# Value projections of the last layer's attention grouped by four head pairs, and its loop written out

**Profiler page.** One profiled execution on the slowest core, in us unless ns is written; L12 is line 12 of the kernel. 1 busy time (PEld: TensorE's weight loads), 2 busy tenths in 40 slices (PEclk: granted clock), 3 DMA queues, 4 the chain that ended last, 5 costly groups with the idle time before them and its releaser, 6 DMA issues. The chain is left out here.

```text
span 1821.8 us, 29866 instructions
## 1 busy us (share of the span) xinstructions
PE 1309.9 (72%) x9162; PEld 711.4 (39%) x9162; DVE 1204.6 (66%) x2854; ACT 772.7 (42%) x1812; POOL 513.1 (28%) x431
## 2 busy tenths in 40 slices
PE   2357871277756566645785987867999999998997
PEld 2135650222722222321224842224555555555433
DVE  4677877622389999858772557766666666666423
ACT  0015540012323233125782258834666666666232
POOL 0545558040076666313551016521000000000000
PEclk9999995589989899857897989888999999999998
DMA  5141101111631220053223523101010000100100
GB/s 182 55 186 36 30 25 40 45 48 29 212 113 74 69 79 36 12 159 65 69 53 102 151 67 65 40 16 61 20 27 17 27 24 15 27 19 21 41 1 23
DMA packets 105243, 108.48 MB, mean 60 GB/s; under 512 B 16007, under 2 KB 85159, under 8 KB 104423
## 3 DMA queue, kind: packets, MB, share of 16 engines
q1 hardware_dynamic: 97991, 92.76, 17.3%
q0 software_dynamic: 7168, 14.69, 2.8%
HBM read 67.42 MB, written 31.59 MB: 54 GB/s over the span
## 5 line engine op out<-in xcount | busy, mean ns | idle before, releaser
L741 DVE TENSOR_REDUCE negmax<-ps 128x1 f32<-128x1024 f32 (+7 forms) x256 | 184.1, 749 | 65.4 <-PE ps L664 37.9
L707 ACT ACTIVATE probs<-ps,negmax 128x1024 f32<-128x1024 f32 (+7 forms) x256 | 187.7, 739 | 40.9 <-DVE negmax L741 40.4
L1774 ACT ACTIVATE probs<-masked,negmax 128x256 f32<-128x256 f32 (+1 forms) x256 | 143.9, 562 | 135.1 <-DVE negmax L1840 130.1
L1276 POOL TENSOR_TENSOR drive<-du,b_spread 128x1024 f32<-128x1024 f32 x64 | 150.3, 2352 | 175.1 <-DMA b_spread<-b_rows 107.9
L1226 PE MATMUL ps<-read,ident 128*128 128x512 f32 x256 | 128.5, 625 | 49.1 <-DVE read L1302 49.1
L664 PE MATMUL ps<-Q,K 128*128 128x512 bf16 (+3 forms) x384 | 121.1, 373 | 53.2 <-ACT probs L707 40.2
L1298 DVE TENSOR_TENSOR_SCAN state<-ps,drive 128x1024 f32<-128x1024 f32 x64 | 146.3, 2286 | 5.4 <-POOL drive L1276 5.4
L1702 PE MATMUL ps<-ident,probs 128*128 128x128 f32 x640 | 121.2, 287 | 31.0 <-ACT farT L1782 30.5
L1261 ACT ACTIVATE ps<-delta,A 128x1024 f32<-128x1024 f32 x64 | 71.6, 1118 | 163.9 <-DVE state L1298 163.8
L804 POOL MEMSET combT<- 128x2048 bf16 x1 | 1.8, 1805 | 457.2 <-POOLq L1582 457.2
L1840 DVE CUSTOM_DVE_ANT_0 masked<-ps,mask 128x256 f32<-128x256 f32 (+1 forms) x256 | 121.8, 476 | 1.2 <-PE ps L1689 1.2
(11 more groups left out here) (321 smaller groups left out, 2799.0 us busy)
## 6 DMA issues: line engine op xcount, KB each, us to landing
b_spread<-b_rows SPq DMA_DIRECT2D x32, 512.0 KB, 3.5
dispatch<-zero_rows SPq DMA_DIRECT2D x17, 512.0 KB, 7.2
xb<-dispatch SPq DMA_DIRECT2D x34, 256.0 KB, 3.2
results<-yo SPq DMA_DIRECT2D x34, 256.0 KB, 2.4
w<-in_L_w SPq DMA_DIRECT2D x32, 256.0 KB, 3.8
VR<-V SPq DMA_DIRECT2D x256, 32.0 KB, 1.9
qk_parts<-parts SPq DMA_DIRECT2D x8, 384.0 KB, 2.7
Q<-qk_parts SPq DMA_DIRECT2D x48, 64.0 KB
```

Of the source, the lines that this page charges most:

```text
L707: nc.scalar.activation(probs[:, u % PR, jt * P:T], src, ACT.Exp, bias=negmax[:, u % PR:u % PR + 1], accum_out=total[:, u % PR:u % PR + 1]) ...
L741: nc.vector.tensor_reduce(negmax[:, u % PR:u % PR + 1], src, AX.X, ALU.max, negate=True).then_inc(mx, 1)
L1276: nc.gpsimd.tensor_tensor(drive[:, n % 2, k, :], t.du[:, k, b * T:(b + 1) * T], bsp[:, n % RING, :], ALU.mult).then_inc(drived, 1)
L1774: nc.scalar.activation(probs[qt % 2][h][:, 0:m], masked[h][:, 0:m], ACT.Exp, bias=negmax[:, u:u + 1], scale=-1.0, accum_out=total[:, u:u + ...
```

**Starting point.**

- Time, median of 3 runs: 1827.74 us (1824.66 to 1828.13)
- Profiled execution: 1823.6 us, span 1821.8 us, mean granted TensorE clock 0.908
- TensorE busy: 1309.9 us, 72% of the span
- VectorE busy: 1204.6 us, 66%
- ScalarE busy: 772.7 us, 42%
- Stretch 1350 to 1400 us (inside this attention): TensorE 46.66 of 50 us, VectorE 33.08, ScalarE 30.89, granted clock 1.00

**Reference program.**

```python
pos = jnp.arange(seq_len); seg = pos // 64
local = seg[None, :] == seg[:, None]
diff = jnp.abs(pos[None, :] - pos[:, None])
allowed = local | ((diff > 0) & (diff % 4 == 0) & (diff <= 4 * 64))
q = (x @ w_q).reshape(B, S, H, Dh)      # k and v alike
scores = jnp.einsum('bqhd,bkhd->bhqk', q, k) * Dh ** (-0.5) + mask
attn = jax.nn.softmax(scores, axis=-1)
out = jnp.einsum('bhqk,bkhd->bqhd', attn, v).reshape(B, S, H * Dh)
return out @ w_o
```

**Change tried.** The value weights of all eight pairs are loaded once, into wv. One product of 512 columns now projects the values of four pairs for one tile of tokens, and V keeps all four. These products stand ahead of the first unit (row 0 of the first four pairs, eight products) and, two to a slot, in slots 4 to 7 of units 0, 7 and 8; the other units project only queries and keys. The permuted activations are kept in the branch's buffer instead of a tile of their own. The loop over pairs is replaced by all 128 slots written out, on TensorE, ScalarE and VectorE (the last not shown, it is the same edit).

```diff
@@ dilated_attention: tiles
+    GROUP = 4
     with s.ctx:
-        w = s.sb("w3", [P, 3, P])
+        w = s.sb("w3", [P, 2, P])
+        wv = s.sb("wv3", [P, PAIRS, P])
         mask = s.sb("mask3", [P, KT, WIDE])
-        xr = s.sb("xnT_by_residue", [P, NT])
+        xr = g.branchT
...
-        V = [s.sb(f"V3_{b}", [P, KT, P]) for b in range(B)]
+        V = [s.sb(f"V3_{b}", [P, KT, GROUP, P]) for b in range(B)]
...
-        PROJ = [(which, c) for which in "qkv" for c in range(2)]
+        def values_in(n, i):
+
+            if i < KT - 4 or n % (2 * GROUP) not in (0, 2 * GROUP - 1) or n == B * PAIRS - 1:
+                return []
+            b = 1 if n % (2 * GROUP) == 0 else 0
+            group = (n + 1) // (2 * GROUP)
+            return [(b, group, kt, (2 * group + b) * KT + kt) for kt in (2 * (i - KT + 4), 2 * (i - KT + 4) + 1)]
+
+        PROJ = [(which, c) for which in "qk" for c in range(2)]
         NPROJ = len(PROJ)
-        IN_SLOT = [[0], [1], [2], [3], [4], [5], [], []]
+        IN_SLOT = [[0], [1], [2], [3], [], [], [], []]
@@ SyncE
             def regroup(n, b):
 
-                sp.wait_ge(copied, n * NPROJ + NPROJ)
-                if not isinstance(n, int) or n >= 2:
+                sp.wait_ge(vcopied, (n // (2 * GROUP) * 2 + b + 1) * KT)
+                if n >= 2:
                     sp.wait_ge(av, n * KT - KT)
                 for r in range(STRIDE):
                     for t in range(STRIDE):
                         sp.dma_start(VR[b][RES * t:RES * (t + 1), :, r, :],
-                                     V[b][RES * r:RES * (r + 1), t:KT:STRIDE, :]).then_inc(regrouped[b], 16)
+                                     V[b][RES * r:RES * (r + 1), t:KT:STRIDE, n // B % GROUP, :]).then_inc(regrouped[b], 16)
 
-            sp.dma_start(w[:], W["wqkv"][0]).then_inc(wloaded, 16)
+            sp.dma_start(w[:], W["wqkv"][0][:, 0:2, :]).then_inc(wloaded, 16)
+            sp.dma_start(wv[:], W["wqkv"].rearrange("h p k n -> p h k n")[:, :, 2, :]).then_inc(vweights, 16)
             sp.dma_start(mask[:], W["mask"]).then_inc(const, 16)
@@ TensorE
-                if which in "qk":
-                    a = b * T + c * CH
-                    mm = nc.tensor.matmul(ps[:, bank, :], w[:, "qk".index(which), :], xr[:, a:a + CH], start=True, stop=True)
-                else:
-                    for k in range(4):
-                        rows = xr[:, b * T + (4 * c + k) * P:b * T + (4 * c + k + 1) * P]
-                        mm = nc.tensor.matmul(ps[:, bank, k * P:(k + 1) * P], rows, w[:, 2, :], start=True, stop=True)
-                mm.then_inc(projected, 1)
+                a = b * T + c * CH
+                nc.tensor.matmul(ps[:, bank, :], w[:, "qk".index(which), :], xr[:, a:a + CH], start=True, stop=True).then_inc(projected, 1)
+
+            def project_values(b, group, kt, bank):
+                four = wv[:, group * GROUP:(group + 1) * GROUP, :].rearrange("p h n -> p (h n)")
+                nc.tensor.matmul(ps[:, bank, :], xr[:, b * T + kt * P:b * T + (kt + 1) * P], four,
+                                 start=True, stop=True).then_inc(vprojected, 1)
 
             def scores(n, b, qt):
                 u = 2 * qt
                 if qt == 0:
                     pe.wait_ge(copied, n * NPROJ + NPROJ)
+                    pe.wait_ge(vcopied, (n // (2 * GROUP) * 2 + b + 1) * KT)
...
                     for j in IN_SLOT[i]:
                         pe.wait_ge(copied, (n + 1) * NPROJ + max(j - 1, 0))
+                        if j == 0 and n > 0 and values_in(n - 1, KT - 1):
+                            pe.wait_ge(vcopied, values_in(n - 1, KT - 1)[-1][3] + 1)
                         project(n + 1, 1 - b, j, PB + j % 2)
+                for row, group, kt, at in values_in(n, i):
+                    if kt < 2:
+                        pe.wait_ge(copied, (n + 2) * NPROJ)
+                    else:
+                        pe.wait_ge(vcopied, at - 1)
+                    project_values(row, group, kt, PB + kt % 2)
                 if last:
                     turn(*last, 1)
 
             pe.wait_ge(permuted, 1)
             for j in range(NPROJ):
                 project(0, 0, j, j)
-            for i in range(2):
-                slot(0, 0, i, True)
-            with pe.Fori(0, PAIRS - 1) as hp:
-                for i in range(2, B * KT + 2):
-                    slot(hp * B + i // KT, i // KT % B, i % KT, True)
-            for i in range(2, B * KT):
-                slot((PAIRS - 1) * B + i // KT, i // KT, i % KT, i < KT)
+            pe.wait_ge(vweights, 16)
+            for kt in range(KT):
+                if kt >= 4:
+                    pe.wait_ge(vcopied, kt - 3)
+                project_values(0, 0, kt, 4 + kt % 4)
+            for n in range(B * PAIRS):
+                for i in range(KT):
+                    slot(n, n % B, i, n < B * PAIRS - 1)
@@ ScalarE
+            def copy_values(n, b, kt, at, bank):
+                act.wait_ge(vprojected, at + 1)
+                if n >= 2 * GROUP - 1:
+                    act.wait_ge(av, n * KT)
+                nc.scalar.copy(V[b][:, kt], ps[:, bank, :].rearrange("p (h d) -> p h d", d=P)).then_inc(vcopied, 1)
...
                 for j in IN_SLOT[i] if more else []:
-                    if PROJ[j][0] in "qv":
+                    if PROJ[j][0] == "q":
                         copy_projected(n + 1, 1 - b, j, PB + j % 2)
+                for row, group, kt, at in values_in(n, i):
+                    copy_values(n, row, kt, at, PB + kt % 2)
```

More of the change, by code:

```diff
@@ L1602, in dilated_attention @@
         copied = s.sem("da_copied")
+        vweights = s.sem("da_value_weights")
+        vprojected = s.sem("da_values_projected")
+        vcopied = s.sem("da_values_copied")
         regrouped = [s.sem(f"da_values_regrouped{b}") for b in range(B)]
@@ L1626, in before @@
                 return n, b, i - k
-            return None if isinstance(n, int) and n == 0 else (n - 1, 1 - b, i - k + KT)
-        PROJ = [(which, c) for which in "qkv" for c in range(2)]
+            return None if n == 0 else (n - 1, 1 - b, i - k + KT)
+        def values_in(n, i):
[5 more added lines that the diff above has]
+        PROJ = [(which, c) for which in "qk" for c in range(2)]
         NPROJ = len(PROJ)
-        IN_SLOT = [[0], [1], [2], [3], [4], [5], [], []]
+        IN_SLOT = [[0], [1], [2], [3], [], [], [], []]
         @block.sync
@@ L1650, in _ @@
                     sp.wait_ge(projected, hp * 2 * NPROJ + 2 * NPROJ)
-                    sp.dma_start(w[:], W["wqkv"][hp + 1]).then_inc(wloaded, 16)
+                    sp.dma_start(w[:], W["wqkv"][hp + 1][:, 0:2, :]).then_inc(wloaded, 16)
                 regroup(hp * B + 1, 1)
@@ L1712, in weigh @@
                     mm = nc.tensor.matmul(ps[HEAD3 * h:HEAD3 * (h + 1), OB + half, qt % HALF * P:(qt % HALF + 1) * P],
-                                          V[b][:, qt, HEAD3 * h:HEAD3 * (h + 1)], ownT[qt % 2][h][:],
+                                          V[b][:, qt, n // B % GROUP, HEAD3 * h:HEAD3 * (h + 1)], ownT[qt % 2][h][:],
                                           start=(qt % HALF == 0), stop=False)
@@ L1765, in copy_projected @@
                                          scale=-HEAD3 ** -0.5).then_inc(copied, 1)
-                elif which == "v":
-                    nc.scalar.copy(V[b][:, 4 * c:4 * c + 4, :], ps[:, bank, :].rearrange("p (k d) -> p k d", d=P)).then_inc(copied, 1)
+            def copy_values(n, b, kt, at, bank):
[3 more added lines that the diff above has]
+                nc.scalar.copy(V[b][:, kt], ps[:, bank, :].rearrange("p (h d) -> p h d", d=P)).then_inc(vcopied, 1)
             def exp(n, b, qt, h):
@@ L1801, in slot @@
                 for j in IN_SLOT[i] if more else []:
-                    if PROJ[j][0] in "qv":
+                    if PROJ[j][0] == "q":
                         copy_projected(n + 1, 1 - b, j, PB + j % 2)
+                for row, group, kt, at in values_in(n, i):
+                    copy_values(n, row, kt, at, PB + kt % 2)
             act.wait_ge(cleared, 2)
             for j in range(NPROJ):
-                if PROJ[j][0] in "qv":
+                if PROJ[j][0] == "q":
                     copy_projected(0, 0, j, j)
[L1809 to L1815, removed]
+            for kt in range(KT):
+                copy_values(0, 0, kt, kt, 4 + kt % 4)
+            for n in range(B * PAIRS):
+                for i in range(KT):
+                    slot(n, n % B, i, n < B * PAIRS - 1)
             end = B * PAIRS - 1
```

**Estimate beforehand.** The prediction took TensorE's work and each slot's own chain as the bound. Its terms, -12 - 1.6 + 16 + 4.5 + 7, gave +14 us, taken as +12 us: 1840 us, range 1830 to 1848.

**Outcome.** Run time stayed within half a per cent, up by 0.32%.

The changed kernel takes 1831.79 us (median of 8 runs, 1829.96 to 1833.96), the kernel before beside it 1825.24 us (1823.11 to 1828.13). The ratio is 1.0032, with a 95% interval of 1.0019 to 1.0044: slower by about 6.5 us. The profiled execution took 1832.68 us, span 1830.9 us, mean granted clock 0.909.

A forecast was written before the change was run, and what follows sets the result against it.

The forecast's parts named there:

- twelve units without values: In 12 units that get no values afterwards, the chunk removed from slot 5 gives back 1.0 us each, 12 us together.
- seven loop edges: The wait of 0.23 us at the loop's edge goes seven times, giving back 1.6 us.
- two products in four slots of three units: Units 0, 7 and 8: slots 4 and 5 grow 1.1 us each, 6 and 7 1.5 us each; 16 us in all.
- scores wait for the last value copies, three times: The next unit's scores wait for two value copies plus a farT copy, about 1.5 us, three times: 4.5 us.
- products ahead of the first unit: Eight products instead of two chunks stand ahead of the first unit: 9.1 - 2.2 = 7 us added.
- The bound by slot and chain: Attention: TensorE is busiest, each slot has its own chain; a projection costs its whole time only where TensorE would not wait.
- the gap in slot 4 that gives nothing back: The chunk in slot 4 fills a 1.01 us gap that stays open without it, so removing it returns nothing.
- a product of 512 columns costs 1.14 us: Value projections: 32 products of 512 columns cost 72.8/64 = 1.14 us each, 36.4 us together, against 36.7 us before.
- The allowance from 14 to 12 us for work that may hide: Some of the waits and of the preamble may hide, so the sum of +14 us was taken as +12 us.
- Its lower end: 1830 us: the preamble and the copies hide entirely, leaving about +2 us; within 0.2% was given chance 0.12.

**Why the direction was right and the size was not.**

**The main cause.** The kernel is slower, by 6.5 us in the medians, because the value products were moved from many places that partly had idle time to a few places that had less of it, which costs 4.2 us, and because the scores of three units now wait for the last copies of the values, which costs 4.3 us; the loop's edges give back 1.9 us. A unit is one pair of heads on one batch row, 16 in all; it has eight slots, one for each tile of 128 queries. TensorE works on the attention in a fixed order, and each tile's slot is as long as the longer of two things: TensorE's own work in it, or the chain of scores, masked minimum, exponential, copy and second transpose. Regrouping takes a piece of values (0.99 us from start to start in slot 5) out of slot 4 and slot 5 of twelve units; only the one in slot 5 shortened anything (5.02 to 4.08 us), slot 4 kept 3.4 us and now waits 1.0 us in it. That gives back 11.3 us. Put in are two products in each of slots 4 to 7 of units 0, 7 and 8, which grow by 0.71, 0.83, 0.95 and 0.94 us without the wait for copies, 10.3 us in all, and eight products ahead of unit 0 in place of two pieces, 5.2 us. That the place decides, and not the amount, a run on the kernel before showed by itself: with one piece of values of each unit moved from slot 5 to slot 6, and no work removed, it took 1814.73 instead of 1825.07 us.

**The sum, term by term.** Predicted and then read from the slots of the changed kernel's trace:

| step | predicted | measured |
|---|---|---|
| twelve units without values | -12 | 12 x -0.94 = -11.3 |
| seven loop edges | -1.6 | 7 x -0.27 = -1.9 |
| two products in four slots of three units | +16 | 3 x 3.43 = +10.3 |
| scores wait for the last value copies, three times | +4.5 | 3 x 1.44 = +4.3 |
| products ahead of the first unit | +7 | +5.2 |
| sum | +14, taken as +12 | +6.6 |

The attention in the trace, without one fall of the clock (3.7 us), is 6.7 us longer, which the sum meets, and the medians differ by 6.5 us. That the medians come so near is in part luck: the profiled spans differ by 9.1 us, and in the profiles of the eight kernels the attention's first product starts at 1237.6 to 1244.1 us, behind the same code.

**What was right.** The bound by slot and chain, the gap in slot 4 that gives nothing back, the loop's edge, and the wait for ScalarE's copies (1.5 us forecast, 1.44 us measured). With the wait for the copies moved from the scores of a unit to its first weighing the changed kernel took 1828.61 instead of 1831.79 us, and the three slots fell from 5.12 to about 3.7 us.

**What was wrong.** The forecast was 1840 us, 12 us above the kernel before; the measured difference is 6.5 us. The step "a product of 512 columns costs 1.14 us" was mis-sized; it measured 0.91 us. The step divided the busy time of the group of query and key projections, 72.8 us, by 64 products. The recorded durations overlap: a narrow piece of values recorded as 1.16 us long was followed by the next instruction 0.99 us after its start. What a product costs in the order is the distance from its start to the next start: 0.91 us (1.82 us for two), and 0.88 us in a row of eight (7.03 us). Two terms hang on it: the three units came out 5.7 us too high and the products ahead of the first unit 1.8 us, together 7.5 us, which is the whole difference between the forecast sum (13.9 us before rounding) and +6.6; the other three terms came out 0.2 us too low. With 0.91 us for a product and 0.99 us for a piece the term of the three units is 11.2 us, so the price makes 4.8 us of its 5.7; the other 0.9 us did hide, about 0.1 us in each of slots 4, 6 and 7 beyond the gaps that were counted. The pieces taken out of the twelve units were priced in the right way, at 1.0 us from start to start, so the two sides of the sum were measured with different rules. The allowance from 14 to 12 us for work that may hide had no row behind it and was put on the wrong place: ahead of the first unit and in the waits for the copies nothing hid.

That 1831.79 us lies inside the stated range, 1830 to 1848 us, confirms nothing. Its lower end stood for the case that the products ahead of the first unit and the copies hide entirely; they cost 5.2 and 4.3 us. The time came near it because the products were cheaper.

**What the difference is not.** Another explanation was the width: that one product of 512 columns is cheaper than four of 128. With four narrow products at each of the same places the kernel took 1832.76 us, 1.0 us more than the changed one (inside the noise), and a pair of pieces took 1.89 us instead of 1.82. The narrow and wide forms cost nearly the same; the wide form saves 0.07 us in a slot with two products.

**The loop and the buffer.** Writing the slots out saves the edge, 3.45 to 3.18 us in slot 2 of seven units. With one piece moved to slot 6 in both, the written-out kernel took 1813.01 us and the looped one 1814.73 us, a difference inside the noise of the medians. But the kernel before, written out and with the branch's buffer and nothing else, took 1835.66 us, 10.6 us more than with the loop. Its trace shows the granted clock at half, 1.2 GHz, for about 7 us at each of five unit starts; the slots between are as long as expected. With the branch's buffer alone the profiled attention took 458.93 us against 458.95 us, and the median was 1828.12 us against 1825.66; what makes up these 2.5 us stays open. So a statement like "the loop is worth x us" does not hold for this kernel without its clock, and the changed kernel's own profile has one such fall, worth 3.7 us, where the kernel before has none in the attention but one stretch at 0.74 behind it. How often the changed kernel's other executions fall was not seen.

What makes the clock fall is open. In all six of these cases (five, and one in the changed kernel) it falls at the end of slot 7, behind slots 6 and 7 in which TensorE waits 0.78 us each for ScalarE's copy of a transposed piece; no longer wait stands in these two slots. The same slots pass at full clock in most units, and in all units of the two looped kernels profiled with these waits. In the profiles of the runs with the moved wait and with narrow products there was no fall in the units, but the last tiles of the attention ran at a mean clock of 0.66 over 10 us. Nor was there one in the two profiles with a piece in slot 6, where the unit is shorter (27.2 instead of 28.03 us) and the wait in slot 6 is filled; which of the two matters, if either, was not tested. DMA traffic is not needed: it was 53 and 54 GB/s in two of the falls and 2 GB/s in the changed kernel's. The Trainium skill's page "TensorE: Matmul & The Clock Gate", section "What's actually happening", says that the gate's window of observation is free-running and does not start with the kernel. That fits falls that come at some units' ends and not at others with the same work; no run here shows the window itself.

**What to carry to other kernels.**

Price an instruction on an engine with a fixed order by the distance from its start to the next start in the timeline, where the next one waits for nothing, on both sides of a sum; the mean duration of a group includes a tail that the next instruction covers (1.14 against 0.91 us here). Before moving work, list the idle time in each slot: a piece costs about what exceeds it, so many small gaps hold more than a few full slots, and a wait for the last copy of a group belongs in front of the first reader of the data. When a variant's time is off by more than its edit explains, read the granted clock per stretch before blaming the edit.

**What the runs showed of the hardware that was not expected.**

The granted clock of one busy core fell to half for 7 to 10 us with no idle time between TensorE's products longer than 0.78 us in the two slots before it, and cost 2.8 to 3.7 us each time. Five such falls in the profiled execution of one kernel cost 14.3 us where the edit saved 1.9 us at the loop's edges; its median was 10.6 us above the kernel before.

Four products of 128 float32 columns took nearly the time of one of 512: 0.95 against 0.91 us, although the trace then has 256 weight loads for them instead of 64. Written-out slots were as long at full clock as in the loop, or 0.27 us shorter at its edge, while in the page the packets of one instruction queue (q8) grew from 41 to 72, and to 70 in the changed kernel.
